# Splitting the states of a selective scan between VectorE and GpSimd: 7 of 16 states get their increments on GpSimd and their decays in PSUM

## The chip, the cores and the metric

The kernel runs on one core of a Trainium2 chip. The metric is the device time of one execution in microseconds; the median of three runs of the kernel before is 1271.03 us (1269.36 to 1272.91).

## The reference, cut to what matters

A token model: patches are embedded, joined with text tokens (16 sequences of 141 tokens, 192 wide), passed through a bidirectional Mamba block and then through a mixture of 8 experts with top 2. The change touches the Mamba block's scan alone, which is computed twice (forward and backward) for 384 channels with 16 states each:

```python
dA = jnp.exp(jnp.einsum('bld,dn->bldn', delta, A))
dBu = jnp.einsum('bld,bln,bld->bldn', delta, Bm, u)
def step(h, inp):
    dA_t, dBu_t, C_t = inp
    h = dA_t * h + dBu_t
    y = jnp.einsum('bdn,bn->bd', h, C_t)
    return (h, y)
```

## The kernel before, in words

Everything is float32. The scan stage is a loop over 8 iterations `it` (4 groups `g` of 4 sequences, 2 directions `d` each). An iteration has 12 steps `k` (`KI`): sequence b = k // 3 of the group, channel block m = k % 3 (128 channels on the partitions). A step lays the 16 states of one sequence side by side in one row of 16 x 141 = 2256 elements (`CW`), state by state, so that one scan instruction runs all of them; the decay at the first time of each state is set to zero (`zero_column`, L1113), which keeps the states apart.

Per step, in order of the data:

- ScalarE, `decay` (L498): 16 activations Exp write the decays `dA`, two buffers in SBUF. It waits for `scan_d` of step k - 2, so it works one step ahead of the scan.
- VectorE, `mult_b` (L1119): the increments `inc` = du x B for all 16 states, from SBUF (`du` in the tile `acts`, B in the tile `bc`, which lies in `work`) into PSUM (banks 0 to 4 of `px`).
- VectorE, `scan` (L1130): one tensor_tensor_scan of 2256 elements, decays from SBUF and increments from PSUM, result `X` in SBUF (three buffers).
- VectorE, `mult_c` (L1142): the C product of the last two states (282 elements), then GpSimd, `mult_c` (L1427): that of the first 14 (`CM`, 1974 elements), in place in `X`. In the last step of all GpSimd has only 6 states (`CM_LAST`).
- TensorE, `sum_states` (L771): the skip term and 16 matmuls with the identity add the states up in `py`, PSUM bank 5 (each is recorded as two instructions, so a step has 2, 4 and 28 of them at L778, L782 and L785). It is written two steps behind the scan.
- VectorE, `finish` (L1160), after every third step: `py` times the gate.

B and C rows of three steps (`bc`, two buffers) come in by `load_chunk` (L308) on SyncE's queue, once VectorE and GpSimd are done with the buffer.

Between these, each engine's order is written out by hand, and the steps of the next iteration's projections are hung into it. VectorE (`group`, L1182) has `conv` (L1099, three instructions, after step 2), `softplus_add` (L1149) and `softplus_mult` (L1154, around the increments after step 9), `finish` at steps 1, 4, 7 and 10 and `add_out` (L1168) at 4 and 5. ScalarE (`group`, L576) does `decay(k)` and then extras of step k (`early_steps` L529, `late_steps` L543): a copy and eight `conv_taps` at 0, two copies and a tap at 1, a copy each at 2 and 3, `silu_u` (L452) at 5, `copy_dbl` and `copy_dt` at 6 to 8, two activations of 1692 elements at 8, one at 9, `copy_z` at 9 to 11 and `silu_z` at 11; the activations at 5, 9 and 11 need another table and the decays behind them need theirs again. TensorE (`group`, L891) puts `proj_u`, `conv`, `out_proj`, `xproj`, `dt_proj` and `proj_z` before and after `sum_states(k - 2)`. The last iteration has no next one; it carries the layer norm and the router instead (`last_steps`, `last_inputs`).

All semaphores count up; `need(eng, sem, v)` waits where v is above zero.

Of the kernel before, what the change touches and what calls it, by code (L numbers as in the profile page):

```python
# [18 lines left out]
ALU = mybir.AluOpType  # L19
# [15 lines left out]
MD = DI // 128  # L35
# [4 lines left out]
CM = 14  # L40
CM_LAST = 6
# [6 lines left out]
CW = NS * L  # L48
PADL = L + 6
# [33 lines left out]
def fusion_kernel(nc, a, out):  # L83
    ctx = ExitStack()
    with ctx:
# [36 lines left out]
        dA = dAf.rearrange("p (s n) -> p s n", s=2)  # L122
# [67 lines left out]
        inc = px[:, 0:5, :].rearrange("p a n -> p (a n)")[:, 0:CW]  # L190
# [27 lines left out]
        zero_col = sem("zero_col")  # L218
# [20 lines left out]
        PARTS = ((0, 80), (80, TP))  # L239

# [24 lines left out]
        def by_pool(it, k, last):  # L265

            return CM_LAST if last and k == KI - 1 else CM

# [7 lines left out]
        def _(sp):  # L276
# [31 lines left out]
            def load_chunk(g, d, b):  # L308
                it, s = 2 * g + d, b % 2
                need(sp, dbu_d, KI * it + MD * (b - 2) + MD)  # L310
                apart(sp)
                need(sp, hc_vec, KI * it + MD * (b - 2) + MD)
# [67 lines left out]
            sp.wait_ge(hc_vec, KI * (2 * NG - 1) + 3 * MD)  # L380
# [24 lines left out]
        def _(act):  # L405
# [92 lines left out]
            def decay(it, s, d, k):  # L498

                b, m = k // MD, k % MD  # L500
                if k == 0:
                    act.wait_ge(delta_d, it + 1)
                need(act, scan_d, KI * it + k - 1)
                rows = dA[:, k % 2, :].rearrange("p (n t) -> p n t", n=NS)
                t0, t1 = (1, L) if d == 0 else (0, L - 1)
                for n in range(NS):
                    last = nc.scalar.activation(rows[:, n, t0:t1], delta[:, s, m, b * L + t0:b * L + t1], ACT.Exp,  # L507
                                                scale=negA[:, d, m, n:n + 1])
                last.then_inc(dA_rdy, 1)

# [153 lines left out]
        def _(pe):  # L664
# [106 lines left out]
            def sum_states(it, d, k, last=False):  # L771

                b, m = k // MD, k % MD
                cm = by_pool(it, k, last)
# [5 lines left out]
                pe.wait_ge(hc_vec, KI * it + k + 1)  # L780
                for n in range(cm, NS):
                    nc.tensor.matmul(dst, ident[:, :], X[:, k % 3, n * L:(n + 1) * L], start=False, stop=False, skip_group_check=True)  # L782
                pe.wait_ge(hc_pool, KI * it + k + 1)
                for n in range(cm):
                    end = nc.tensor.matmul(dst, ident[:, :], X[:, k % 3, n * L:(n + 1) * L],  # L785
                                           start=False, stop=(n == cm - 1), skip_group_check=True)
# [227 lines left out]
        def _(dve):  # L1014
# [96 lines left out]
            by_state = lambda x: x.rearrange("p (n t) -> p n t", n=NS)  # L1111

            def zero_column(it, d, k):  # L1113
# [3 lines left out]
                nc.vector.memset(by_state(dA[:, k, :])[:, :, t0:t0 + 1], 0.0).then_inc(zero_col, 1)  # L1117

            def mult_b(it, s, k):  # L1119

                b, m = k // MD, k % MD
                if k == 0:
                    dve.wait_ge(du_d, it + 1)
                if m == 0:
                    dve.wait_ge(bc_ld[b % 2], 64 * it + 32 * (b // 2) + 32)
                need(dve, scan_d, KI * it + k)
                nc.vector.tensor_tensor(by_state(inc), du[:, s, m, b * L:(b + 1) * L].unsqueeze(1).to_broadcast([128, NS, L]),  # L1127
                                        by_state(bc[:, b % 2, 0, :]), ALU.mult).then_inc(dbu_d, 1)

            def scan(it, d, k):  # L1130
# [3 lines left out]
                need(dve, y_mm, KI * it + k - 2)  # L1134
                dve.wait_ge(dA_rdy, KI * it + k + 1)
                dve.wait_ge(dbu_d, KI * it + k + 1)
                x, dec, add = X[:, k % 3, :], dA[:, k % 2, :], inc
                if d == 1:
                    x, dec, add = x[:, ::-1], dec[:, ::-1], add[:, ::-1]
                nc.vector.tensor_tensor_scan(x, dec, add, 0.0, ALU.mult, ALU.add).then_inc(scan_d, 1)  # L1140

            def mult_c(it, k, last):  # L1142

                o = by_pool(it, k, last) * L
                x = X[:, k % 3, o:]
                dve.wait_ge(scan_d, KI * it + k + 1)
                nc.vector.tensor_tensor(x, x, bc[:, k // MD % 2, 1, o:], ALU.mult).then_inc(hc_vec, 1)  # L1147
# [34 lines left out]
            def group(g, first, last):  # L1182
                for d in range(2):
# [3 lines left out]
                    for k in range(KI):  # L1187
                        scan(it, d, k)
# [12 lines left out]
                        if not more and k == 2:  # L1201
                            reciprocal_root(5, TP, 0, 3 * GTILES)
                            dve.wait_ge(dA_rdy, KI * it)
# [12 lines left out]
                        mult_c(it, k, not more)  # L1216
# [12 lines left out]
            softplus_add(0, 0)  # L1229
# [270 lines left out]
```

## Time and profile before

| | us |
|---|---|
| median of three runs | 1271.03 |
| the profiled execution | 1269.42 |
| its span | 1267.5 |

The profiled execution lies 1.6 us under the median and 1.9 us over its own span. The scan stage runs from about 85 to 958 us. Before it come loads, the embedding and the first projections, behind it routing and the experts. In the profile, lines named DVE are VectorE, ACT ScalarE, POOL GpSimd, PE TensorE's matmuls. A row of the timeline has the start, the duration (both in us), the engine, the line, the operation, the output and inputs by tile name with shapes, and in brackets how long the engine had been idle before and who released it. A row that stands for several instructions has their count behind the x.

### The profile page before, as it was taken

What the parts mean: (1) busy time and instruction counts of PE and PEld (TensorE: products, weight loads), DVE (VectorE), ACT (ScalarE), POOL (GpSimd) and SP (SyncE); (2) the same over time, 40 slices, a digit from 0 to 9 for tenths busy, and PEclk for the clock granted to TensorE, in tenths of its full rate; (3) what the DMA queues carried; (4) which work ended last, traced back from release to release, by engine and by line L of the source; (5) the groups of instructions that cost most, each with busy time, mean ns of one, the idle gap of its engine ahead of it and who ended that gap; (6) DMA issues with size and microseconds to landing.
All of it is one profiled execution on the core that took longest, in us unless ns stands there. A gap on an engine that the chain in (4) does not pass through costs nothing. (4 is left out here: it accounts for less than half of the span.)

```text
span 1267.5 us, 18512 instructions
## 1 busy us (share of the span) xinstructions
PE 1036.4 (82%) x6422; PEld 933.5 (74%) x6422; DVE 1020.9 (81%) x938; ACT 779.6 (62%) x2092; POOL 583.4 (46%) x275
## 2 busy tenths in 40 slices
PE   3869879887898988888789898857998279999994
PEld 3747668877877867777787786757887179999884
DVE  1778999999989999899999999999875855555552
ACT  0387996688599779669867976974660023333331
POOL 0004544545455454545444454544431356666663
PEclk9867989988998989899898899878879579999998
DMA  7140422133222232222332123322324712222223
GB/s 205 43 152 1 148 75 74 73 101 121 74 76 74 85 138 74 75 73 76 106 114 76 74 74 112 111 73 79 122 82 124 191 27 38 38 39 35 38 38 77
DMA packets 40498, 107.91 MB, mean 85 GB/s; under 512 B 9411, under 2 KB 27802, under 8 KB 32202
## 3 DMA queue, kind: packets, MB, share of 16 engines
q1 hardware_dynamic: 30766, 97.33, 23.4%
q0 software_dynamic: 8256, 8.64, 4.7%
q10 hardware_dynamic: 1403, 1.01, 0.3%
q8 instruction: 42, 0.69, 0.2%
q14 instruction: 31, 0.25, 0.1%
HBM read 97.74 MB, written 10.17 MB: 85 GB/s over the span
## 5 line engine op out<-in xcount | busy, mean ns | idle before, releaser
L1434 POOL TENSOR_TENSOR work<-work 128x1974 f32<-128x1974 f32 x96 | 417.8, 4352 | 540.2 <-DVE work L1147 540.2
L1140 DVE TENSOR_TENSOR_SCAN work<-work,px 128x2256 f32<-128x2256 f32 x96 | 465.2, 4846 | 25.9 <-ACT work L507 22.4
L507 ACT ACTIVATE work<-acts,negA 128x140 f32<-128x140 f32 x1536 | 474.0, 399 | 19.1 <-DVE work L1140 18.8
L785 PE MATMUL px<-work,ident 128*128 128x141 f32 x2672 | 371.3, 300 | 5.2 <-POOL work L1434 5.2
L785 PEld LDWEIGHTS px<-work,ident 128*128 128x128 f32 x2672 | 364.7, 206 | 6.5 <-POOL work L1434 6.0
L1127 DVE TENSOR_TENSOR px<-acts,work 128x2256 f32<-128x2256 f32 x96 | 241.1, 2511 | 3.0
L698 PE MATMUL pg<-xT,work 96*128 (+1 forms) x368 | 117.6, 471 | 39.6 <-ACT upad L427 16.8
L698 PEld LDWEIGHTS pg<-xT,work 96*128 96x128 f32 x368 | 76.6, 218 | 65.5 <-issue 47.3
L1418 POOL DMA_INDIRECT sums<-acts,xp_w x43 | 87.9, 2043 | 44.8 <-POOL xp_w L1410 34.9
L652 ACT ACTIVATE acts<-pg,acts 128x128 f32<-128x128 f32 x132 | 38.9, 365 | 108.2 <-PE pg L991 108.2
L982 PE MATMUL px<-acts 128*128 128x192 f32 x516 | 92.2, 328 | 0.0
L778 PE MATMUL px<-acts,diagD 128*128 128x141 f32 x192 | 49.8, 347 | 44.4 <-DVE acts L1165 44.4
L778 PEld LDWEIGHTS px<-acts,diagD 128*128 128x128 f32 x192 | 39.6, 226 | 63.0 <-DVE acts L1165 50.7
L652 ACT ACTIVATE acts<-px,acts 128x128 f32<-128x128 f32 x126 | 37.2, 365 | 76.3 <-PE px L991 76.3
L982 PEld LDWEIGHTS px<-acts 128*128 128x128 f32 x516 | 82.3, 190 | 1.6 <-ACT acts L652 0.3
L766 PE MATMUL pg<-out_w,acts 128*94 128x192 f32 x276 | 59.5, 381 | 27.9 <-DVE h L1174 27.9
L782 PE MATMUL px<-work,ident 128*128 128x141 f32 x400 | 78.3, 329 | 0.0
L766 PEld LDWEIGHTS pg<-out_w,acts 128*94 128x94 f32 x276 | 52.2, 193 | 32.0 <-DVE h L1174 29.3
L1357 DVE COPY acts<-work 96x1536 f32 x43 | 41.8, 973 | 40.0 <-DVE acts L1374 38.6
L782 PEld LDWEIGHTS px<-work,ident 128*128 128x128 f32 x400 | 68.7, 231 | 0.0
L991 PE MATMUL pg<-acts 96*128 96x128 f32 x528 | 64.4, 280 | 0.5 <-DVE acts L1365 0.5
L991 PEld LDWEIGHTS pg<-acts 96*128 96x128 f32 x528 | 63.6, 196 | 0.9 <-DVE acts L1365 0.9
(162 smaller groups left out, 1140.4 us busy)
## 6 DMA issues: line engine op xcount, KB each, us to landing
work<-bc_rows SPq DMA_DIRECT2D x64, 1128.0 KB, 8.4
work<-in_W2b SPq DMA_DIRECT2D x8, 579.0 KB, 10.5
work<-in_W1T SPq DMA_DIRECT2D x8, 576.0 KB, 10.2
work<-in_patches SPq DMA_DIRECT2D x1, 2304.0 KB, 16.5
out<-sums SPq DMA_DIRECT2D x1, 1692.0 KB, 7.0
sums<-h SPq DMA_DIRECT2D x1, 1440.0 KB
normalised<-acts SPq DMA_DIRECT2D x2, 480.0 KB
work<-in_patches SPq DMA_DIRECT2D x1, 768.0 KB, 8.0
```

The costliest lines, as they stand in the source:

```text
L507: last = nc.scalar.activation(rows[:, n, t0:t1], delta[:, s, m, b * L + t0:b * L + t1], ACT.Exp, scale=negA[:, d, m, n:n + 1])
L698: last = nc.tensor.matmul(dst[:, half, 0:HG], in_w[0:KD, d, c, 128 * m:128 * (m + 1)], xT[0:KD, c, bass.ds(g * GT + half * HG, HG)], start ...
L766: last = nc.tensor.matmul(dst[0:TP, o // 2, D * (o % 2):D * (o % 2) + D], us[:, d, m, TP * j:TP * (j + 1)], out_w[:, d, m, :], start=(m == ...
L778: nc.tensor.matmul(dst, diagD[:, d, m, :], us[:, d, m, b * L:(b + 1) * L], start=(m == 0), stop=False, skip_group_check=True)
L782: nc.tensor.matmul(dst, ident[:, :], X[:, k % 3, n * L:(n + 1) * L], start=False, stop=False, skip_group_check=True)
L785: end = nc.tensor.matmul(dst, ident[:, :], X[:, k % 3, n * L:(n + 1) * L], start=False, stop=(n == cm - 1), skip_group_check=True)
L982: last = nc.tensor.matmul(px[:, 2 + s % 2, 0:D], mid[:, s % 2, f, :], w2[s % 2][:, D * f:D * (f + 1)], start=(f == 0), stop=(f == FM - 1))
L991: last = nc.tensor.matmul(pair[s % 2][:, 2 * f // FM, ST * (f % (FM // 2)):ST * (f % (FM // 2) + 1)], w1[s % 2][0:KD, c, 128 * f:128 * (f ...
L1127: nc.vector.tensor_tensor(by_state(inc), du[:, s, m, b * L:(b + 1) * L].unsqueeze(1).to_broadcast([128, NS, L]), by_state(bc[:, b % 2, 0, ...
L1140: nc.vector.tensor_tensor_scan(x, dec, add, 0.0, ALU.mult, ALU.add).then_inc(scan_d, 1)
L1418: pool.indirect_dma_start(acc, bass.IndirectOffsetOnAxis(to_now[:, s:s + 1], 0), ye[:, s], None, compute_op=ALU.add).then_inc(ye_st[s], 16)
L1434: nc.gpsimd.tensor_tensor(x, x, bc[:, b % 2, 1, 0:o], ALU.mult).then_inc(hc_pool, 1)
```

## The change

States 0 to 6 (`NP` = 7, `PW` = 987 elements) go a way of their own; states 7 to 15 (`DW` = 1269 elements) keep theirs.

- GpSimd computes the increments of the 7 (`inc_p`, two buffers in SBUF), two steps ahead, and the C products of all 16, in two instructions: after the first scan for the 7, after the second for the 9. Its order in a step is C product of 7, increments of 7 for step k + 2, C product of 9.
- ScalarE writes the decays of the 9 first, into SBUF (two buffers), then those of the 7 into PSUM (`dA_p`, banks 3 and 4, one buffer). The latter wait for the first scan of step k - 1 (`scan_p`).
- VectorE runs two scans per step: first the 7 (decays PSUM, increments SBUF), then the 9 (decays SBUF, increments PSUM). Between them it copies the next step's du into PSUM (`drive`), and its own increments, 9 states, then take `drive` instead of `du`. Its C product is gone but for the 9 states of the last step of all.
- TensorE adds the 7 first, then the 9. `load_chunk` no longer waits for VectorE's C product.

The diff, cut to its core:

```diff
+NP = 7
+PW = NP * L
+DW = CW - PW
-        dA = dAf.rearrange("p (s n) -> p s n", s=2)
+        dA = dAf[:, 0:2 * DW].rearrange("p (s n) -> p s n", s=2)
+        inc_p = dAf[:, 2 * DW:].rearrange("p (s n) -> p s n", s=2)
-        inc = px[:, 0:5, :].rearrange("p a n -> p (a n)")[:, 0:CW]
+        inc = px[:, 0:3, :].rearrange("p a n -> p (a n)")[:, 0:DW]
+        drive = px[:, 2, DW - 2 * 512:DW - 2 * 512 + L]
+        dA_p = px[:, 3:5, :].rearrange("p a n -> p (a n)")[:, 0:PW]
...
# ScalarE, decay
+                step = delta[:, s, m, b * L + t0:b * L + t1]
+                rows = by_state(dA[:, k % 2, :])
+                for n in range(NP, NS):
+                    last = nc.scalar.activation(rows[:, n - NP, t0:t1], step, ACT.Exp, scale=negA[:, d, m, n:n + 1])
                 last.then_inc(dA_rdy, 1)
+                if k == 0:
+                    act.wait_ge(zero_col, 2 * it + 1)
+                else:
+                    act.wait_ge(scan_p, KI * it + k)
+                rows = by_state(dA_p)
+                for n in range(NP):
+                    last = nc.scalar.activation(rows[:, n, t0:t1], step, ACT.Exp, scale=negA[:, d, m, n:n + 1])
+                last.then_inc(dAp_rdy, 1)
...
# TensorE, sum_states
+                pe.wait_ge(hc_p, KI * it + k + 1)
+                for n in range(NS):
+                    if n == NP and final(k, last):
+                        pe.wait_ge(hc_vec, 1)
+                    elif n == NP:
+                        pe.wait_ge(hc_pool, KI * it + k + 1)
...
# VectorE
+            def copy_drive(it, s, k):
                 b, m = k // MD, k % MD
                 if k == 0:
                     dve.wait_ge(du_d, it + 1)
+                need(dve, dbu_d, KI * it + k)
+                nc.vector.tensor_copy(drive, du[:, s, m, b * L:(b + 1) * L]).then_inc(drive_cp, 1)
+            def mult_b(it, s, k):
+                dve.wait_ge(drive_cp, KI * it + k + 1)
...
+                nc.vector.tensor_tensor(by_state(inc), drive.unsqueeze(1).to_broadcast([128, NS - NP, L]),
+                                        by_state(bc[:, b % 2, 0, PW:]), ALU.mult).then_inc(dbu_d, 1)
+            def scan_pool_states(it, d, k):
+                need(dve, y_mm, KI * it + k - 2)
+                dve.wait_ge(bp_d, KI * it + k + 1)
+                dve.wait_ge(dAp_rdy, KI * it + k + 1)
+                scan_part(X[:, k % 3, 0:PW], dA_p, inc_p[:, k % 2, :], d).then_inc(scan_p, 1)
+            def scan_own_states(it, d, k):
...
+                scan_part(X[:, k % 3, PW:], dA[:, k % 2, :], inc, d).then_inc(scan_d, 1)
...
-                        scan(it, d, k)
+                        scan_pool_states(it, d, k)
+                        if k + 1 < KI:
+                            copy_drive(it, d, k + 1)
+                        elif more:
+                            copy_drive(it + 1, e, 0)
+                        scan_own_states(it, d, k)
...
-                        mult_c(it, k, not more)
+                        if final(k, not more):
+                            mult_c(it, k)
...
# GpSimd
+            def mult_b(it, s, k):
...
+                need(pool, scan_p, KI * it + k - 1)
+                nc.gpsimd.tensor_tensor(by_state(inc_p[:, k % 2, :]), du[:, s, m, b * L:(b + 1) * L].unsqueeze(1).to_broadcast([128, NP, L]),
+                                        by_state(bc[:, b % 2, 0, 0:PW]), ALU.mult).then_inc(bp_d, 1)
...
                     for k in range(KI):
+                        pool.wait_ge(scan_p, KI * it + k + 1)
+                        mult_c(k, slice(0, PW)).then_inc(hc_p, 1)
+                        if k + 2 < KI:
+                            mult_b(it, d, k + 2)
+                        elif more:
+                            mult_b(it + 1, 1 - d, k + 2 - KI)
+                        if not final(k, not more):
+                            pool.wait_ge(scan_d, KI * it + k + 1)
+                            mult_c(k, slice(PW, CW)).then_inc(hc_pool, 1)
```

## Rows read from the trace of the kernel before

**Rows 1.** Page, busy time of each engine over the whole span.

```profile
PE 1036.4 (82%) x6422; PEld 933.5 (74%) x6422; DVE 1020.9 (81%) x938; ACT 779.6 (62%) x2092; POOL 583.4 (46%) x275
```

**Rows 2.** Windows, one iteration: start:end, length, busy us of PE, PEld, DVE, ACT, POOL, then PEclk, DMA share, GB/s.

```profile
409.00:514.70 105.70, 89.22 (x535) 79.30 (x535) 100.65 (x50) 83.02 (x219) 52.61 (x12) 0.92 0.26 89
```

**Rows 3.** Timeline, the first scans of the first and of the last iteration.

```profile
90.60 4.85 DVE L1140 TENSOR_TENSOR_SCAN work<-work,px 128x2256 f32<-128x2256 f32 x1 [1.90 <-ACT work L507]
...
835.61 4.85 DVE L1140 TENSOR_TENSOR_SCAN work<-work,px 128x2256 f32<-128x2256 f32 x1
```

**Rows 4.** Timeline, steps 0 and 1 of one iteration, VectorE, ScalarE's decays, GpSimd.

```profile
409.02 4.85 DVE L1140 TENSOR_TENSOR_SCAN work<-work,px 128x2256 f32<-128x2256 f32 x1
...
409.48 4.93 ACT L507 ACTIVATE work<-acts,negA 128x140 f32<-128x140 f32 x16
...
413.90 2.52 DVE L1127 TENSOR_TENSOR px<-acts,work 128x2256 f32<-128x2256 f32 x1
...
416.33 0.44 DVE L1147 TENSOR_TENSOR work<-work 128x282 f32<-128x282 f32 x1
416.69 4.84 DVE L1140 TENSOR_TENSOR_SCAN work<-work,px 128x2256 f32<-128x2256 f32 x1
416.85 4.37 POOL L1434 TENSOR_TENSOR work<-work 128x1974 f32<-128x1974 f32 x1 [3.29 <-DVE work L1147]
```

**Rows 5.** Waits from 210 to 850 us (six iterations): total us, times, longest.

```profile
DVE acts L1165 <- PE px L785: 18.8, 12, 4.8
...
DVE work L1140 <- ACT work L507: 14.4, 6, 2.5
```

**Rows 6.** Other sizes: groups by line and form (busy us, mean ns), then GpSimd's timeline.

```profile
L1301 DVE TENSOR_TENSOR_SCAN upad<-upad 94x24 f32<-94x24 f32 x8 | 1.0, 194 | 0.0
...
L1147 DVE TENSOR_TENSOR work<-work 128x1410 f32<-128x1410 f32 x1 | 1.6, 1628 | 0.0
...
950.07 4.38 POOL L1434 TENSOR_TENSOR work<-work 128x1974 f32<-128x1974 f32 x1 [12.39 <-DVE work L1147]
956.50 1.98 POOL L1434 TENSOR_TENSOR work<-work 128x846 f32<-128x846 f32 x1 [2.05 <-DVE work L1147]
```

**Rows 7.** Timeline behind the scan stage, VectorE beside GpSimd while routing tables are built.

```profile
1000.23 0.68 DVE L1330 TENSOR_TENSOR acts<-acts,upad 94x516 bf16<-94x516 bf16 x1
1000.84 1.75 DVE L1328 TENSOR_TENSOR xT<-acts,upad 94x1536 bf16<-94x1536 bf16 x1
1001.00 3.36 POOL L250 TENSOR_TENSOR acts<-acts 94x1032 bf16<-94x1032 bf16 x1 [42.52 <-DVE acts L1330]
1002.51 2.40 DVE L1330 TENSOR_TENSOR acts<-acts,upad 94x516 bf16<-94x516 bf16 x1
```

**Rows 8.** VectorE's groups with two SBUF inputs that are hung into the scan stage.

```profile
L1108 DVE SCALAR_TENSOR_TENSOR acts<-upad,conv_w,acts 128x564 f32<-128x564 f32 x24 | 19.3, 804 | 0.6
...
L1152 DVE SCALAR_TENSOR_TENSOR acts<-acts 128x1692 f32<-128x1692 f32 x8 | 15.2, 1899 | 1.5 <-ACT acts L496 1.5
```

**Rows 9.** ScalarE's extras and TensorE's projections: timeline of steps 0 and 5, one group.

```profile
404.51 2.06 PE L698 MATMUL pg<-xT,work 96*128 x8
...
407.14 2.43 ACT L444 ACTIVATE diag_conv<-ident,conv_w 128x128 f32<-128x128 f32 x8
...
450.39 3.87 PE L766 MATMUL pg<-out_w,acts 128*94 128x192 f32 x12 [3.56 <-DVE h L1174]
...
454.36 1.28 ACT L457 ACT_TABLE_LOAD   x1 [8.06 <-PE pg L766]
...
463.56 4.85 DVE L1140 TENSOR_TENSOR_SCAN work<-work,px 128x2256 f32<-128x2256 f32 x1 [2.45 <-ACT work L507]
...
L491 ACT ACTIVATE acts<-acts 128x1692 f32<-128x1692 f32 x5 | 8.1, 1615 | 0.2
```

**Rows 10.** TensorE's projection at the start of the stage, and the page's loads of B and C.

```profile
91.14 4.10 PE L698 MATMUL pg<-xT,work 96*128 96x282 f32 x8 [6.14 <-issue]
...
work<-bc_rows SPq DMA_DIRECT2D x64, 1128.0 KB, 8.4
```

More of the change, by code:

```diff
@@ L263, in score_cols, with final @@
             return pg[0:TP, n // 4, 2 * D + 3 * NE * (n % 4):2 * D + 3 * NE * (n % 4 + 1)]
-        def by_pool(it, k, last):
-            return CM_LAST if last and k == KI - 1 else CM
+        def final(k, last):
+            return last and k == KI - 1
         def of_batch(x, b):
@@ L779, in sum_states @@
                                  start=(m == 0), stop=False, skip_group_check=True)
[L780 to L784, printed above, removed]
+                pe.wait_ge(hc_p, KI * it + k + 1)
[4 more added lines that the diff above has]
+                        pe.wait_ge(hc_pool, KI * it + k + 1)
                     end = nc.tensor.matmul(dst, ident[:, :], X[:, k % 3, n * L:(n + 1) * L],
-                                           start=False, stop=(n == cm - 1), skip_group_check=True)
+                                           start=False, stop=(n == NS - 1), skip_group_check=True)
                 end.then_inc(y_mm, 1)
@@ L1116, in zero_column @@
                 need(dve, scan_d, KI * it + k - 1)
-                nc.vector.memset(by_state(dA[:, k, :])[:, :, t0:t0 + 1], 0.0).then_inc(zero_col, 1)
-            def mult_b(it, s, k):
+                last = nc.vector.memset(by_state(dA[:, k, :])[:, :, t0:t0 + 1], 0.0)
+                if k == 0:
+                    need(dve, scan_p, KI * it)
+                    last = nc.vector.memset(by_state(dA_p)[:, :, t0:t0 + 1], 0.0)
+                last.then_inc(zero_col, 1)
+            def copy_drive(it, s, k):
                 b, m = k // MD, k % MD
@@ L1424, in tiles, with mult_c @@
                     scatter(i, i * UN + s, s)
-            def mult_c(it, k, last):
-                b, o = k // MD, by_pool(it, k, last) * L
-                if k % MD == 0:
-                    pool.wait_ge(bc_ld[b % 2], 64 * it + 32 * (b // 2) + 32)
-                pool.wait_ge(hc_vec, KI * it + k + 1)
-                x = X[:, k % 3, 0:o]
-                nc.gpsimd.tensor_tensor(x, x, bc[:, b % 2, 1, 0:o], ALU.mult).then_inc(hc_pool, 1)
+            def mult_b(it, s, k):
+                b, m = k // MD, k % MD
+                if k == 0:
+                    pool.wait_ge(du_d, it + 1)
+                if m == 0:
+                    pool.wait_ge(bc_ld[b % 2], 64 * it + 32 * (b // 2) + 32)
+                need(pool, scan_p, KI * it + k - 1)
+                nc.gpsimd.tensor_tensor(by_state(inc_p[:, k % 2, :]), du[:, s, m, b * L:(b + 1) * L].unsqueeze(1).to_broadcast([128, NP, L]),
+                                        by_state(bc[:, b % 2, 0, 0:PW]), ALU.mult).then_inc(bp_d, 1)
+            def mult_c(k, part):
+                x = X[:, k % 3, part]
+                return nc.gpsimd.tensor_tensor(x, x, bc[:, k // MD % 2, 1, part], ALU.mult)
             def group(g, last):
                 for d in range(2):
+                    it, more = 2 * g + d, d == 0 or not last
                     for k in range(KI):
-                        mult_c(2 * g + d, k, last and d == 1)
+                        pool.wait_ge(scan_p, KI * it + k + 1)
[7 more added lines that the diff above has]
+                            mult_c(k, slice(PW, CW)).then_inc(hc_pool, 1)
+            mult_b(0, 0, 0)
+            mult_b(0, 0, 1)
             group(0, False)
```

39 lines of the change are left out of this document (14 added, 25 removed).

## Prediction

> **What bounds the kernel now.** I read the page's busy times first: no engine is full over the span [rows 1], so a stage has to be looked at. The windows of one iteration of the scan stage show VectorE busy 100.65 of 105.70 us, TensorE 89.22, ScalarE 83.02, GpSimd 52.61 [rows 2]. The timeline gives the step: 7.67 us from scan to scan where nothing is hung in (409.02 to 416.69 with a memset of 0.07), made of 4.85 + 2.52 + 0.44 with starts overlapping by about 0.08 where nothing is waited for; GpSimd starts 0.16 us behind the scan, ends inside it and then idles 3.29 us [rows 4]. The view of waits says that VectorE's idle time is 5.5 us an iteration: 18.8 / 6 for TensorE's sums and 14.4 / 6 for the decays of step 6 [rows 5]. Seven iterations lie between the first scan at 90.60 and that of the last iteration at 835.61, 106.4 us each [rows 3]. So an iteration is 12 x 7.67 = 92.0, extras of 9.0 on VectorE, and 5.5 of waits. VectorE sets the time; ScalarE and TensorE have 15 to 20% left, which matters below.
>
> **VectorE's work, part by part.** A scan costs 4846 ns for 2256 elements and 194 for 24 [rows 4, 6], so 2.084 ns an element and 144 fixed: 2.20 us for 987 elements, 2.79 for 1269. The product costs 2.52 for 2256; the slope from 282 (0.44) to 1410 elements (1.63) is 1.05 ns, with 0.15 fixed [rows 4, 6], so 1.48 for 1269. The copy of 141 elements isn't in the trace; a product of its size would be 0.30, I take 0.29; the bounds are 0.15 and 0.44 (the 282 row). Less the overlaps of starts the new step is 2.12 + 0.21 + 2.83 + 1.40 = 6.56. The saving is 1.11 us a step, 13.3 an iteration, if nothing else were late. The copy's bounds are worth 1.8 us an iteration either way.
>
> **GpSimd's work.** 1974 elements take 4.38 and 846 take 1.98 with VectorE idle [rows 6]: 2.13 ns an element, 0.18 fixed. The three instructions are 2.28 + 2.28 + 2.88 = 7.44 us a step, 89.3 an iteration, three times 0.05 for semaphores on top. That broadcasting du costs more isn't seen: a broadcast product ran 1.77 us for 1032 elements (bf16) [rows 7], counted from the end of the VectorE instruction that held it up. If its whole 3.36 were the rate, it would be 3.2 us per increment and 8.4 a step.
>
> **What GpSimd and VectorE do to each other.** Now they hardly overlap outside the scan, which takes one input from PSUM and is 4.85 with and without GpSimd beside it (the one at 90.60 had none) [rows 3, 4]. The other case: a VectorE product with two SBUF inputs takes 0.68 us alone and 2.40 when it is issued while GpSimd works, ending 0.55 behind it; and GpSimd's instruction, issued 0.16 behind a VectorE product of 1.75 us, ends 1.77 behind that one [rows 7]. I read: the two exclude each other, whoever waits goes next. GpSimd will be busy 90% of the time, and the extras with two SBUF inputs pay. Conv's three taps of 0.80 [rows 8] come after the increments of step 2: the first waits 0.2, GpSimd's C product of 9 (2.88) goes in behind it, then taps two and three: +3.2 us. softplus_add and softplus_mult (1.9 each) [rows 8] each meet a running GpSimd instruction with about 1.6 and 1.5 us left: +3.1. Together +6.3 an iteration, bounds 0 and 13 (a full 2.88 for four or five of them).
>
> **What is late next: ScalarE.** Sixteen decays take 4.93 us, 0.308 each [rows 4]: 2.77 for the 9, 2.16 for the 7. The total is unchanged, but the 7 have one buffer. They can start only when the first scan of the step before has ended, so ScalarE runs 4.5 us ahead at most, and everything queued behind (extras, the next 9) moves back with them. From the end of scan_p(k - 1) it has 7.09 us plus the extras of step k before the decays of step k + 1 are complete, and 2 x 6.56 - 2.2 = 10.9 to do it: extras over 3.8 us stall VectorE. I walked through one iteration with the durations above:
> - Step 0: copy 0.64, taps 2.43 [rows 9], 2.77, 2.16 make 8.00 behind scan_p(0)'s start; VectorE was ready at 6.6: 1.4 lost.
> - Step 1: copy_u(1) (8.6) lets TensorE project (2.06 at speed, 4.10 after idling [rows 9, 10]; I take 2.9), then sum_states(11) of the iteration before (5.0), done at 16.6; finish waits from 13.2 to 16.9: 3.7 lost.
> - Step 5: finish and add_out at step 4, out_proj 3 us (3.87 in the trace), silu_u with a table load 2.9, the table back 1.28, decays 4.93. The trace's chain is the same and ends in a wait of 2.45 before the scan [rows 9]; with VectorE faster and the same chain 4.0 is lost.
> - Step 8: a copy and two activations of 1.61 [rows 9] are 3.95: 1.6 lost; step 11: 0.4.
> Sum 11.1 against 5.5 now, +5.6. Bounds: nothing on top of the 5.5, and 2.16 more at each of the six places where ScalarE releases somebody, +13 on my figure. I take the walk, since all its durations have rows; only the writes of 0.308 are now into PSUM, for which there is no row.
>
> The Trainium skill (ScalarE: Activation LUTs, Step-by-step) says that ScalarE writes to PSUM faster than to SBUF. [...]
>
> **The other queues.** A load of B and C lands 8.4 us after its issue (median) [rows 10], its second half is issued 0.5 later; GpSimd asks for the next chunk 7.4 + 2.3 us behind the product that freed the buffer, and later than that wherever VectorE is late. I cost it at nothing; its cover is 0.7 us, so at slow landings it is up to 1 us four times. SyncE loses one wait. TensorE's sums start with the 7 states; its work is unchanged, behind GpSimd's last product by some 4 us with two steps to go.
>
> **The sum.** An iteration: -13.3 + 6.3 + 5.6 = -1.4 us, seven times -10. The last iteration is held by the router's exchange between TensorE and ScalarE; its last step is now 8.57 us from scan to the end of GpSimd's product (950.07 less 0.16 to 958.48 [rows 6]) and becomes 2.12 + 2.83 + 1.48 = 6.4, -2, and I add -1 for its early steps (bounds 0 and -5). 1269.4 - 13 = 1256.6 on the profiled execution; the median lies 1.6 above it: 1258. The large saving on VectorE is spent on exclusion and on late decays.
>
> **The rivals.**
> - *No exclusion to speak of* (float32 operands or these engines' timing escape it). For: the rows that show it are bf16 only [rows 7], and where VectorE is late anyway GpSimd idles. Against: both directions of waiting are in them. -6.3 x 7 = -44, 1214; with quicker decays down to 1207. Chance 0.19.
> - *TensorE and ScalarE answer late* (the slower side). Place: steps 1 and 5. TensorE now idles 6 us before proj_u(2), and behind such idle time the same eight matmuls took 4.10 us instead of 2.06 [rows 9, 10]. +1.2 for the projection, +1.1 for the sum, +1 for out_proj is +3.4 an iteration: 1282. It decides from 1.9 us more per iteration than I reckoned, which takes up the 13 us of the sum over seven iterations. GpSimd at 8.4 a step (102 with semaphores, + 6.2 of exclusion) gives an iteration of 108 and 1281; the two partly together reach 1300. Chance 0.28.
> - *The place of the operand counts, not the number*: VectorE's second operand comes from SBUF in scan_p and in its new product, from PSUM in the scan that today runs undisturbed. If that second one goes by what it shares with GpSimd, 2.20 + 1.48 more exclude each step: 7.44 + 3.7 = 11.1, 12 times, + 6.2 = 140 an iteration, about 1530. The change would then not do what it says. No row has such an instruction beside GpSimd. Chance 0.07.
>
> The Trainium skill (SBUF — State Buffer, Who interferes with whom) counts inputs: only two in SBUF (or a 2-port mode) contend with GpSimd, and the one who started first holds on for the whole instruction. The trace agrees for two inputs (2.40 against 0.68) and for one as the first operand (4.85 both ways).
>
> **How the numbers follow.** The forecast case has 0.46; its own range is 1243 to 1274. 0.3% (3.8 us) is about what a measurement of this kernel can tell from no change. Faster: 0.33 of the forecast case and 0.19 of the first rival, 0.52. Same: 0.07 of the forecast case, 0.07 of the second rival, 0.14. Slower: 0.06, 0.21 and 0.07, 0.34. The range reaches from the first rival's lower end, 1207, to the second's upper one, 1300; the third is left out.
>
> **What would show it.** Right: scans of 2.20 and 2.79 us, a product of 1.48, GpSimd at 2.28 and 2.88 with longer records (4 to 5 us) only at conv and softplus; conv's taps above 0.80 in the mean; scan_p waiting for ScalarE at steps 0, 5 and 8, finish waiting some 3.7 us at step 1; a period of 105 us. Wrong: VectorE's extras at their old durations (first rival), TensorE's eight matmuls near 4 us each time at step 1 (second), scan_p or the product stretched at every step (third), or scan_p waiting for GpSimd's increments, for which I see no reason while a step averages over 7.6 us.

## The result and the profile after

| | median us | lowest to highest | ratio, 95% interval |
|---|---|---|---|
| before | 1270.95 | 1269.36 to 1272.91 | |
| after | 1277.28 | 1276.28 to 1278.97 | 1.005, 1.0032 to 1.0069 |

The change makes the kernel slower by 0.5%, where 1258 was forecast. The time lies inside the range, on the wrong side of no change. The profiled span is 1274.7 us, 7.2 more than before.

The page of the kernel after, busy times and the groups of the change (busy us, mean ns of one, idle time before and who ended it); the first line answers to [rows 1]:

```profile
PE 1041.9 (82%) x6422; PEld 939.1 (74%) x6422; DVE 955.6 (75%) x1043; ACT 780.2 (61%) x2092; POOL 856.7 (67%) x466
...
L1154 DVE TENSOR_TENSOR_SCAN work<-work,px 128x1269 f32<-128x1269 f32 x96 | 267.1, 2782 | 0.0
L1154 DVE TENSOR_TENSOR_SCAN work<-px,work 128x987 f32<-128x987 f32 x96 | 211.8, 2206 | 72.5 <-ACT px L519 67.1
L1471 POOL TENSOR_TENSOR work<-acts,work 128x987 f32<-128x987 f32 x96 | 202.0, 2105 | 87.1 <-DVE acts L1186 87.1
L519 ACT ACTIVATE px<-acts,negA 128x140 f32<-128x140 f32 x672 | 209.3, 363 | 39.1 <-DVE work L1154 38.6
...
L1147 DVE TENSOR_TENSOR px<-px,work 128x1269 f32<-128x1269 f32 x96 | 142.3, 1482 | 4.8
```

VectorE does 65 us less, GpSimd 273 more, and the span still grows: VectorE's new instructions are as short as forecast, and the scan of the 7 now waits (72.5 us over the whole run).

Groups by line and form of the kernel after, VectorE, 200 to 850 us (six iterations); the first and third line answer to [rows 8]:

```profile
L1119 DVE SCALAR_TENSOR_TENSOR acts<-upad,conv_w,acts 128x564 f32<-128x564 f32 x18 | 30.6, 1698 | 0.4
L1138 DVE COPY px<-acts 128x141 f32<-128x141 f32 x72 | 20.6, 286 | 0.0
L1180 DVE SCALAR_TENSOR_TENSOR acts<-acts 128x1692 f32<-128x1692 f32 x6 | 20.1, 3356 | 0.0
L1186 DVE TENSOR_TENSOR acts<-acts 128x1692 f32<-128x1692 f32 x6 | 19.3, 3222 | 0.0
```

Conv's taps take 1698 ns where they took 804, the softplus pair 3356 and 3222 where the same six iterations of the kernel before have 1896 and 1916 (the prediction took 1.9 us each [rows 8]). Nothing else on VectorE is stretched in these six iterations: (1.698 - 0.804) x 3 + 1.46 + 1.31 = 5.45 us an iteration.

The view of waits of the kernel after, VectorE alone, the six iterations from 200 to 846.6 us (total, times, longest), beside [rows 5]:

```profile
DVE work L1154 <- ACT px L519: 48.7, 25, 5.3
DVE acts L1193 <- PE px L796: 41.0, 12, 5.1
```

That is 8.1 + 6.8 = 15.0 us an iteration, where it was 5.5. The timeline of VectorE shows where, in the stretch of one iteration's length from 405.00 (step 11 of one iteration) to 512.7 us (step 10 of the next):

```profile
412.54 2.21 DVE L1154 TENSOR_TENSOR_SCAN work<-px,work 128x987 f32<-128x987 f32 x1 [0.86 <-ACT px L519]
...
420.24 2.21 DVE L1154 TENSOR_TENSOR_SCAN work<-px,work 128x987 f32<-128x987 f32 x1 [1.00 <-ACT px L519]
...
430.44 0.60 DVE L1193 TENSOR_TENSOR acts<-px,acts 128x423 f32<-128x423 f32 x1 [5.09 <-PE px L796]
...
438.97 5.17 DVE L1119 SCALAR_TENSOR_TENSOR acts<-upad,conv_w,acts 128x564 f32<-128x564 f32 x3
444.06 2.21 DVE L1154 TENSOR_TENSOR_SCAN work<-px,work 128x987 f32<-128x987 f32 x1
...
450.67 2.20 DVE L1154 TENSOR_TENSOR_SCAN work<-px,work 128x987 f32<-128x987 f32 x1
...
469.52 2.21 DVE L1154 TENSOR_TENSOR_SCAN work<-px,work 128x987 f32<-128x987 f32 x1 [4.16 <-ACT px L519]
...
484.29 0.60 DVE L1193 TENSOR_TENSOR acts<-px,acts 128x423 f32<-128x423 f32 x1 [3.06 <-PE px L796]
...
494.39 2.21 DVE L1154 TENSOR_TENSOR_SCAN work<-px,work 128x987 f32<-128x987 f32 x1 [1.48 <-ACT px L519]
```

The six waits are 0.9 and 1.0 (before steps 0 and 1), 5.1 (the sums at step 1), 4.2 (before step 6), 3.1 (the sums at step 7) and 1.5 (before step 9). The two for sums have one cause on TensorE: a projection that waits for a copy of ScalarE stands in its order ahead of the sums. Its timeline and ScalarE's, around step 1 and step 7:

```profile
420.81 4.05 PE L709 MATMUL pg<-xT,work 96*128 x8 [3.11 <-ACT upad L430]
...
424.90 0.64 ACT L430 ACTIVATE upad<-pg 128x564 f32<-128x564 f32 x1 [4.24 <-PE pg L709]
425.13 5.28 PE L796 MATMUL px<-work,ident 128*128 128x141 f32 x32
...
475.45 2.24 PE L766 MATMUL pg<-dbl,dt_w 12*128 12x282 f32 x4 [1.89 <-ACT acts L486]
...
478.25 6.00 PE L796 MATMUL px<-work,ident 128*128 128x141 f32 x32
```

`proj_u(2)` waits for ScalarE to copy the projection before it out of PSUM, and `sum_states(11)`, whose last product GpSimd had ended at 414.64, stands behind it. After 3.11 us of idle time the eight matmuls take 4.05 us, and the granted clock of that stretch was 0.51, TensorE's lower level of 1.2 GHz. The same eight took 4.10, 4.10, 2.14, 3.70 and 4.10 us in the other iterations from 200 to 850, each behind 2.5 to 3.4 us of idle time. Windows of the kernel after, columns as in [rows 2]:

```profile
420.80:424.90 4.10, 4.09 (x10) 3.02 (x11) 4.10 (x3) 0.00 (x0) 3.54 (x3) 0.51 0.58 244
478.00:486.00 8.00, 8.00 (x43) 7.38 (x43) 4.94 (x5) 5.82 (x18) 8.00 (x4) 0.73 0.00 1
404.80:512.50 107.70, 92.77 (x546) 82.64 (x544) 91.41 (x62) 83.58 (x224) 86.28 (x36) 0.88 0.26 87
```

At step 7 `dt_proj(1)` waits 1.89 us for ScalarE's `copy_dt`, and the sums behind it run at a granted clock of 0.73 and take 6.00 us. Over the whole iteration ScalarE is busy 78% and TensorE 86%, against 79 and 84 in [rows 2]: their averages hardly move, and the waits lie in single places.

The balance: the first scan comes at 91.91 (1.3 later than in [rows 3]), that of the last iteration at 846.61, so seven iterations take 107.8 us each, 1.4 more than before; the last one is 3 us shorter, and what comes behind the scan stage 0.8. 1.3 + 9.7 - 3.0 - 0.8 = 7.2, by which the span grew. An iteration adds up from the rows: 12 x 6.56 + 9.0 + 5.45 + 15.0 = 108.2, where 107.8 was measured.

### The profile page after: what moved, and what is told of

It reads as the page before. It is cut to its first block and busy times, and to the rows that moved or that the text cites. A ratio compares the mean times of both kernels' runs of the same rounds, so it can differ in the third digit from the quotient of the medians.

```text
span 1274.7 us, 18965 instructions
## 1 busy us (share of the span) xinstructions
PE 1041.9 (82%) x6422; PEld 939.1 (74%) x6422; DVE 955.6 (75%) x1043; ACT 780.2 (61%) x2092; POOL 856.7 (67%) x466
## 5 line engine op out<-in xcount | busy, mean ns | idle before, releaser
L1477 POOL TENSOR_TENSOR work<-work 128x987 f32<-128x987 f32 (+1 forms) x191 | 502.8, 2638 | 180.2 <-DVE work L1154 180.1
L796 PE MATMUL px<-work,ident 128*128 128x141 f32 x3072 | 431.3, 303 | 0.0
L796 PEld LDWEIGHTS px<-work,ident 128*128 128x128 f32 x3072 | 426.3, 210 | 0.0
L511 ACT ACTIVATE work<-acts,negA 128x140 f32<-128x140 f32 x864 | 270.9, 399 | 5.9 <-DVE work L1154 5.7
L1154 DVE TENSOR_TENSOR_SCAN work<-work,px 128x1269 f32<-128x1269 f32 x96 | 267.1, 2782 | 0.0
L1154 DVE TENSOR_TENSOR_SCAN work<-px,work 128x987 f32<-128x987 f32 x96 | 211.8, 2206 | 72.5 <-ACT px L519 67.1
L1471 POOL TENSOR_TENSOR work<-acts,work 128x987 f32<-128x987 f32 x96 | 202.0, 2105 | 87.1 <-DVE acts L1186 87.1
L519 ACT ACTIVATE px<-acts,negA 128x140 f32<-128x140 f32 x672 | 209.3, 363 | 39.1 <-DVE work L1154 38.6
L709 PE MATMUL pg<-xT,work 96*128 (+1 forms) x368 | 120.9, 481 | 46.0 <-ACT upad L430 20.2
L1147 DVE TENSOR_TENSOR px<-px,work 128x1269 f32<-128x1269 f32 x96 | 142.3, 1482 | 4.8
L709 PEld LDWEIGHTS pg<-xT,work 96*128 96x128 f32 x368 | 78.8, 224 | 73.1 <-issue 53.7
L663 ACT ACTIVATE acts<-pg,acts 128x128 f32<-128x128 f32 x132 | 38.8, 365 | 108.2 <-PE pg L1002 108.2
L1441 POOL DMA_INDIRECT acts<-normalised,xp_w x43 | 47.3, 1099 | 35.2 <-POOL xp_w L1438 32.7
```

The lines of the kernel that those rows point to most:

```text
L511: last = nc.scalar.activation(rows[:, n - NP, t0:t1], step, ACT.Exp, scale=negA[:, d, m, n:n + 1])
L519: last = nc.scalar.activation(rows[:, n, t0:t1], step, ACT.Exp, scale=negA[:, d, m, n:n + 1])
L709: last = nc.tensor.matmul(dst[:, half, 0:HG], in_w[0:KD, d, c, 128 * m:128 * (m + 1)], xT[0:KD, c, bass.ds(g * GT + half * HG, HG)], start ...
L1147: nc.vector.tensor_tensor(by_state(inc), drive.unsqueeze(1).to_broadcast([128, NS - NP, L]), by_state(bc[:, b % 2, 0, PW:]), ALU.mult).the ...
L1154: return nc.vector.tensor_tensor_scan(x, dec, add, 0.0, ALU.mult, ALU.add)
L1471: nc.gpsimd.tensor_tensor(by_state(inc_p[:, k % 2, :]), du[:, s, m, b * L:(b + 1) * L].unsqueeze(1).to_broadcast([128, NP, L]), by_state(b ...
```

## The experiments

"Period" is the time from the first scan of the stage to that of the last iteration, divided by seven; "waits" is VectorE's idle time over six iterations, divided by six; both are read from the one execution that was profiled (of e11 the slowest of its four, 1236.53). Edits are against the kernel after unless another is named. The kernel before, beside which each was timed, had 1272.34 us for the first four, 1269.77 for the next four and 1270.41 for the last four.

| | median us | ratio to before | period | waits |
|---|---|---|---|---|
| before | 1270.95 | 1 | 106.4 | 5.5 |
| after | 1277.28 | 1.005 | 107.8 | 15.0 |
| e1_free_buffer | 1278.55 | 1.0034 (0.9997 to 1.0072) | 108.1 | 15.3 |
| e2_pool_yields | 1236.97 | 0.973 (0.9694 to 0.9766) | 102.1 | 14.3 |
| e3_no_drive | 1333.39 | 1.0485 (1.0449 to 1.052) | 115.7 | 7.9 |
| e4_three_states | 1275.9 | 1.0031 (1.0005 to 1.0056) | 107.8 | 9.5 |
| e5_sums_first | 1268.19 | 0.998 (0.9968 to 0.9992) | 106.4 | 13.1 |
| e6_few_decays | 1222.26 | 0.9623 (0.9603 to 0.9642) | 99.5 | 6.9 |
| e7_yields_and_sums_first | 1235.17 | 0.9709 (0.9677 to 0.9741) | 102.0 | 13.7 |
| e8_before_sums_first | 1264.85 | 0.9964 (0.9945 to 0.9982) | 105.2 | 4.1 |
| e9_free_buffer_sums_first | 1272.51 | 0.9997 (0.9969 to 1.0024) | 107.1 | 13.9 |
| e10_silu_between | 1235.45 | 0.9715 (0.9699 to 0.9731) | 101.5 | 13.1 |
| e11_and_taps_moved | 1232.35 | 0.9688 (0.9672 to 0.9705) | 101.6 | 12.4 |
| e12_before_same_order | 1265.07 | 0.9963 (0.9945 to 0.9981) | 105.7 | 3.5 |

**Does the single PSUM buffer hold ScalarE up?** ScalarE writes all 16 decays into the two SBUF buffers (the 7 over rows of the 9), and the scan of the 7 reads constant decays in PSUM, so that no decay waits for a scan of the step before. The results are not those of the reference. ScalarE gets one wait on itself per step, some 0.13 us (2.85 us from the first of the nine to the first of the seven, where it was 2.72). The SBUF decays keep their two buffers, so ScalarE still waits for the second scan of step k - 2.

```diff
-                if k == 0:
-                    act.wait_ge(zero_col, 2 * it + 1)
-                else:
-                    act.wait_ge(scan_p, KI * it + k)
-                rows = by_state(dA_p)
```

> The changed kernel, but the 7 decays no longer go to the one PSUM buffer: ScalarE does the same 16 activations and writes the 7 over rows of the two-buffered SBUF decays, and the first scan reads constant decays from PSUM. The values are wrong; the work of every engine is the same, but for one wait of ScalarE on itself per step (some 0.2 us). Theory A (the single buffer makes ScalarE late, and TensorE's answers behind it): VectorE's waits for ScalarE fall from 8.2 us an iteration to the 2.4 of the kernel before, those for TensorE from 6.8 to about 3, total 1277 - 8 x 9.5 = 1200, at most 1220. Theory B (the waits come from GpSimd's exclusion of VectorE and from sums that start later, not from the buffer): the waits stay above 10 us an iteration and the total above 1260.

Nothing changes: 1278.55, waits of 15.3. The buffer isn't what makes the decays late. ScalarE's own waits for VectorE's scans fall from 4.6 to 1.7 us an iteration, and those for TensorE rise from 17.9 to 19.4 (210 to 850 us). The same with the sums put first (below), where decays are all that VectorE waits for:

> The kernel of e5 (sums first on TensorE) with e1's freed buffer: all 16 decays into the two-buffered SBUF decays, constant decays in the first scan, wrong values. In e5 ScalarE still waits 7 us an iteration for the first scan of the step before. Theory D (ScalarE's amount of work, not the buffer): that wait moves elsewhere, the time is e5's, 1260 to 1270. Theory A revived (the buffer binds once the sums are out of the way): 1268 - 7 x 5 = 1233.

1272.51, waits of 13.9 against 13.1 with the one buffer. The theory that I had written into the prediction falls twice. One of the ten executions took 1257.94 us, as one of the eight of e1 took 1262.63; why is not known, and the medians don't hang on them. ScalarE still waits 5.1 us an iteration for a scan here, all of it in one place, at step 5, right ahead of the `silu_u` for which it then waits 6.6 us for TensorE (460.03 in its timeline), where it would have stood anyway. More than two buffers were not tried.

**What does the exclusion cost?** GpSimd stands back where VectorE has its extras with two SBUF inputs.

```diff
                         mult_c(k, slice(0, PW)).then_inc(hc_p, 1)
+                        if more and k == 9:
+                            pool.wait_ge(du_d, it + 2)
...
+                        if more and k == 2:
+                            pool.wait_ge(conv_d, it + 2)
```

> The changed kernel, with two waits more on GpSimd: it holds its C product of 9 states in step 2 until conv is done, and its increments in step 9 until softplus_mult is done. Nothing else changes, the values are those of the reference. If exclusion of VectorE's two-input extras is on the path, conv's taps go back from 5.1 to 2.4 us together and the softplus pair from 6.6 to 3.8, 5.4 us an iteration: 1277 - 7 x 5.4 = 1239; theory A allows that part of it is taken up by waits for ScalarE at steps 10 and 11, then 1250. If GpSimd's own lateness is what counts (theory B: sums that start later), the added waits cost as much as they bring: 1277 or more.

1236.97, forecast 1239: 40 us less than after, 35 less than the kernel before beside it. Groups by form of this run, 200 to 810 us:

```profile
L1154 DVE TENSOR_TENSOR_SCAN work<-px,work 128x987 f32<-128x987 f32 x72 | 158.9, 2206 | 44.1 <-ACT px L519 41.8 <-POOL work L1471 2.3
...
L1119 DVE SCALAR_TENSOR_TENSOR acts<-upad,conv_w,acts 128x564 f32<-128x564 f32 x18 | 14.4, 803 | 0.4
...
L1186 DVE TENSOR_TENSOR acts<-acts 128x1692 f32<-128x1692 f32 x6 | 11.5, 1912 | 0.0
L1180 DVE SCALAR_TENSOR_TENSOR acts<-acts 128x1692 f32<-128x1692 f32 x6 | 11.4, 1895 | 0.0
...
L1477 POOL TENSOR_TENSOR work<-work 128x1269 f32<-128x1269 f32 x72 | 207.7, 2885 | 15.0 <-DVE acts L1119 15.0
...
L1471 POOL TENSOR_TENSOR work<-acts,work 128x987 f32<-128x987 f32 x71 | 149.9, 2111 | 40.1 <-DVE acts L1186 33.9 <-DMA work<-bc_rows 5.8
```

The extras are back at the durations of [rows 8], the waits stay (14.3), and 12 x 6.56 + 9.0 + 14.3 = 102.0 is the measured period. GpSimd pays with 49 us of idle time in six iterations, which hardly anybody waits for: 2.3 us.

**Does the number of SBUF inputs decide?** VectorE's product takes du from SBUF again; the copy is still made.

```diff
-                nc.vector.tensor_tensor(by_state(inc), drive.unsqueeze(1).to_broadcast([128, NS - NP, L]),
+                nc.vector.tensor_tensor(by_state(inc), du[:, s, m, b * L:(b + 1) * L].unsqueeze(1).to_broadcast([128, NS - NP, L]),
```

> The changed kernel, but VectorE's product of 9 states reads du from SBUF again (two SBUF inputs) in place of its copy in PSUM; the copy is still made, so the step has the same instructions. If two SBUF inputs exclude GpSimd, the product's record grows from 1.48 us by the rest of a GpSimd instruction, 1 to 2.8 us, in nearly every step: 1277 + 96 x 1 to 96 x 2.8, so 1370 to 1540. If the exclusion seen at conv and softplus has another cause than the number of SBUF inputs: 1277.

1333.39: slower, as the exclusion has it, but by 56 us where I had expected 93 or more. Groups by form, 200 to 900 us:

```profile
L1147 DVE TENSOR_TENSOR px<-acts,work 128x1269 f32<-128x1269 f32 x73 | 200.1, 2741 | 3.5
...
L1477 POOL TENSOR_TENSOR work<-work 128x1269 f32<-128x1269 f32 x73 | 293.3, 4017 | 0.0
```

The product goes from 1482 to 2741 ns, 1.26 us a step or 15.1 an iteration, but 7.1 of these fill what was waiting before (15.0 to 7.9), so the period grows by 7.9. The mechanism was right, and I hadn't taken off the waits. The exclusion runs both ways: GpSimd's product takes 4017 ns where it takes 2885 undisturbed. The copy of 286 ns a step saves 56 us.

**Does the number of states matter?** `NP` = 3 instead of 7.

> The changed kernel with 3 states instead of 7 on the new way (increments take four PSUM banks, the 3 decays one). VectorE's product grows by 4 states, 0.59 us a step, the single buffer holds ScalarE back by 0.92 us instead of 2.16. Theory A: VectorE's waits for ScalarE fall by more than half, from 8.2 to under 4 us an iteration, those for TensorE from 6.8 by 2 or more; against 7.1 us more of products (some of which hide in former waits) the total is 1255 to 1275. Theory B: the waits stay, as GpSimd's longest instruction grows from 2.88 to 4.1 us and excludes for longer: 1290 to 1330.

1275.9 and the same period of 107.8. A step of VectorE becomes 0.58 us longer (scans of 1028 and 3956 ns, product 2069), 7.0 an iteration. Its extras give 1.7 of it back: conv's taps (1421 ns) and softplus_mult (3836) still run into GpSimd's longer product of 4208 ns, softplus_add (1895) no longer does. That leaves 5.3 more of work, and the waits shrink by 5.5. The time lies between what the two theories had forecast and decides neither, but it says that what the split takes from VectorE between 3 and 7 states comes back as waiting.

**Are the sums' waits TensorE's order?** `proj_u(2)` at step 1 and `dt_proj(1)` at step 7 go behind `sum_states`.

```diff
-                if k == 1 and not late:
+                if k == 1 and late:
                     proj_u(*n, 2)
...
-                if k == 7 and not late:
+                if k == 7 and late:
                     dt_proj(*n, 1)
```

> The changed kernel with two of TensorE's steps swapped: at step 1 proj_u(2) and at step 7 dt_proj(1) come behind sum_states(k - 2) and no longer ahead of it. Both wait for a copy of ScalarE that stands behind the decays. With the single buffer out as the cause, theory C is that VectorE waits because exchanges between TensorE and ScalarE stand ahead of the sums that finish needs: VectorE's waits for TensorE fall from 6.8 us an iteration to under 2.5, 1277 - 7 x 4.5 = 1245, the range 1235 to 1255. Theory D (ScalarE has too much to do; any wait removed at finish comes back as a wait for decays): VectorE's waits for ScalarE grow by what those for TensorE lose, 1270 or more.

> Both changes that keep the values: GpSimd gives way at conv and softplus, and the sums go first on TensorE at steps 1 and 7. Theory C: the two are independent, 1237 - 7 x 4.5 = 1206, the range 1195 to 1220. Theory D: with GpSimd out of the way ScalarE is the bound, 1230 or more.

VectorE's waits from 200 to 838.4 us (sums first), then from 200 to 811.8 us (sums first and GpSimd standing back):

```profile
DVE work L1154 <- ACT px L519: 78.8, 37, 5.3
```

```profile
DVE work L1154 <- ACT px L519: 80.8, 35, 5.3
DVE work L1154 <- PE px L796: 1.5, 1, 1.5
```

The 41.0 us for sums are gone, and 30 of them are back as waits for decays. It is worth 9 us alone (1268.19) and nothing that can be told apart beside the other edit (1235.17 against 1236.97, the intervals overlap). The kernel before gains 5 us by it, as the next run says:

> The kernel before with the same swap on TensorE. There VectorE waits 3.1 us an iteration for the sums, nearly all at steps 1 and 7. Theory C: these go, 1272 - 7 x 2.5 = 1254. Theory D: 1265 to 1272, as the decays of step 6 are waited for anyway.

1264.85, waits of 4.1 instead of 5.5. In all three runs the time is within 2 us of what theory D allowed, and 11 us or more away from theory C's.

**Is it ScalarE's amount of work?** Of the 7 decays in PSUM only one is computed, except in a first step that fills the buffer; the others keep old values.

```diff
-                for n in range(NP):
+                for n in range(NP if begins(it) and k == 0 else 1):
```

> The changed kernel, but ScalarE computes one of the 7 decays in PSUM instead of all (the others keep the values of the first step): 1.85 us less of ScalarE per step, the waits as they are. The values are wrong. Theory D: VectorE's waits for ScalarE go from 8.2 us an iteration to under 2, those for TensorE lose 2 or more as its partners answer sooner, 1277 - 7 x 8 = 1221 or less. Theory C alone (order, not volume): the waits for ScalarE at step 6, behind silu_u, stay as they are but for the 1.85 of one step, so 1277 - 7 x 4 = 1249 or more.

1222.26, 55 us less than after, close to theory D's 1221; the waits for decays, at 3.5 us an iteration, stay above the 2 that it had forecast. The results are not those of the reference. VectorE's waits from 200 to 797 us:

```profile
DVE work L1154 <- ACT px L519: 20.9, 7, 3.5
DVE acts L1193 <- PE px L796: 20.6, 10, 3.0
```

Six decays less a step are 6 x 0.31 x 12 = 22 us less of ScalarE an iteration; the waits fall from 15.0 to 6.9, and these 8.1 are all but 0.2 of what the period falls by. Both kinds of wait halve, those for TensorE too: from 200 to 800 us TensorE's own waits for ScalarE ahead of its projections at L709 fall from 29.4 to 6.3 us.

That doesn't make ScalarE full. Of the 107.7 us in the window above it is idle for 24.1. Its waits in the kernel after, 210 to 850 us (six iterations):

```profile
ACT L460 <- PE pg L777: 33.5, 6, 6.3
...
ACT acts L453 <- PE pg L742: 28.7, 12, 3.0
ACT acts L486 <- PE pg L766: 24.7, 12, 2.4
ACT px L519 <- DVE work L1154: 23.6, 18, 2.3
ACT upad L430 <- PE pg L709: 20.5, 6, 4.3
...
ACT work L511 <- DVE work L1154: 4.2, 6, 0.7
```

It stands 17.9 us an iteration behind TensorE's answers and 4.6 behind VectorE's scans. So the run shows that the decays' amount counts; it doesn't show that the amount alone does.

**Or only where ScalarE's extras stand?** On top of the two edits together, `silu_u` goes from step 5 between the two groups of decays of step 6; then conv's taps go from step 0 to step 4 of the iteration before as well.

```diff
                 last.then_inc(dA_rdy, 1)
+                if k == 6 and more:
+                    silu_u(it + 1, 1 - d)
...
+                        if k == 4 and not last:
+                            conv_taps(it + 2, d)
```

> The kernel of e7 (both changes that keep the values) with silu_u of step 5 put behind the 9 SBUF decays of step 6: ScalarE fills the 5.5 to 6.3 us in which it waits for out_proj with 2.8 us of decays. No work is added or taken away. Theory D: VectorE's wait of 5.0 us before the first scan of step 6 falls to about 2.2, 1235 - 7 x 2.8 = 1215, the range 1210 to 1222. If the wait at step 6 only hides one behind it (theory E: another chain is as long), 1230 or more.

> e10's kernel with the eight conv_taps of 2.43 us moved from step 0 to step 4 of the iteration before, where ScalarE waits for out_proj. Theory D: the waits for decays at steps 1 and 2 shrink by up to 2.4 us an iteration, 1215 - 7 x 2 = 1201, the range 1195 to 1210. If steps 0 to 2 are held by TensorE's projections and not by ScalarE: no difference to e10.

1235.45 where 1215 was forecast: theory D misses, and the time is theory E's. VectorE's waits for decays in two timelines, with both edits and then with `silu_u` moved as well:

```profile
415.57 2.21 DVE L1154 TENSOR_TENSOR_SCAN work<-px,work 128x987 f32<-128x987 f32 x1 [2.23 <-ACT px L519]
450.93 2.21 DVE L1154 TENSOR_TENSOR_SCAN work<-px,work 128x987 f32<-128x987 f32 x1 [5.04 <-ACT px L519]
465.23 2.21 DVE L1154 TENSOR_TENSOR_SCAN work<-px,work 128x987 f32<-128x987 f32 x1 [0.71 <-ACT px L519]
```

```profile
413.86 2.21 DVE L1154 TENSOR_TENSOR_SCAN work<-px,work 128x987 f32<-128x987 f32 x1 [3.59 <-ACT px L521]
446.22 2.21 DVE L1154 TENSOR_TENSOR_SCAN work<-px,work 128x987 f32<-128x987 f32 x1 [2.03 <-ACT px L521]
463.53 2.21 DVE L1154 TENSOR_TENSOR_SCAN work<-px,work 128x987 f32<-128x987 f32 x1 [3.73 <-ACT px L521]
```

The wait of 5.04 shrinks to 2.03, and the next one grows from 0.71 to 3.73: in front of the decays of step 8 ScalarE now waits for TensorE's `dt_proj`, as its timeline in the latter run has it:

```profile
457.88 0.73 ACT L486 ACTIVATE acts<-pg,chan 128x564 f32<-128x564 f32 x1 [4.71 <-PE pg L766]
```

Moving the taps too gives 1232.35 where 1201 was forecast, with waits of 12.4: the lowest time of all kernels here with the reference's results, though its interval overlaps those of the others without exclusion.

The same three order changes on the kernel before, without the split:

> The kernel before with the same three changes of order (sums first, silu_u behind the decays of step 6, conv_taps at step 4), so without the split of the states. VectorE waits 5.5 us an iteration there, and can save no more than that: 1270 - 7 x 4.5 = 1238, the range 1230 to 1250. Theory D says that the split pays once ScalarE's work is placed in its gaps: e11 is then below this kernel by 25 us or more.

1265.07 where 1238 was forecast: the waits fall from 5.5 to 3.5 only. (`silu_u` comes behind all 16 decays of step 6 here, since they aren't in two groups.) e11 lies 33 us below it, as theory D had asked. So of the 38 us between the kernel before and the best one here, 5 are the order's, and 33 come from the split once GpSimd stands back.

## Why the prediction was wrong, point by point

- **VectorE's new step.** Right: scans of 2.206 and 2.782 us, product of 1.482 and copy of 0.286 where 2.20, 2.79, 1.48 and 0.29 were forecast. From scan to scan it is 6.61 us where nothing is hung in (444.06 to 450.67), forecast 6.56; 13.3 us an iteration were saved.
- **GpSimd's work.** Right, a little too dear: increments of 2.105 us where 2.28 was taken, C products of 2.278 and, undisturbed (e2), 2.885 for 2.28 and 2.88.
- **Exclusion.** Right in kind and nearly in size: 5.45 us an iteration where 6.3 was forecast, and shown by undoing it (e2, -40 us) and by spreading it (e3, +56 us). Its first rival, no exclusion, would have given 1214 and is out. The third, the place of the operand, is out as well: the scans with one input in PSUM, in either place, are not stretched (2197 to 2215 and 2774 to 2790 ns over all 96 of each), nor is the product with its first input there.
- **What is late next: the step that failed.** The walk gave 11.1 us of waits an iteration; they measured 15.0, and 15.7 in the iteration shown. Of the 4.6 missing there, most is a place not walked at all, the sums at step 7 (3.1) behind `dt_proj(1)`, which in turn waits for ScalarE's `copy_dt`. The sums at step 1 add 1.4 (5.1 instead of 3.7), where TensorE's eight matmuls took 4.05 us and I had taken 2.9. The waits for decays came out near their figures: by place, before steps 0, 1, 6 and 9, they are 0.9, 1.0, 4.2 and 1.5 against 0.4, 1.4, 4.0 and 1.6. The place at step 7 could be seen in the kernel before: [rows 5] have 12 waits for sums in six iterations, two an iteration, and the one at step 7 is short there:

```profile
476.75 0.60 DVE L1165 TENSOR_TENSOR acts<-px,acts 128x423 f32<-128x423 f32 x1 [0.68 <-PE px L785]
```

The reason that I gave, the one buffer of the 7 decays, is wrong: two runs without it wait as long. The terms of the walk didn't use it either; they add up durations of ScalarE and TensorE, and so most of them held without it. What the runs show in its place is an exchange between two engines in a fixed order: VectorE's waits halve when ScalarE has 22 us less to do (e6, 6.9), and they move to other places and hardly shrink when the same work is put in another order (15.0 to 13.1 in e5; 14.3 to 13.7, 13.1 and 12.4 in e7, e10 and e11).

- **The sum.** Forecast 105.0 us an iteration, measured 107.8; 2.8 x 7 = 20 us is the whole of the error of 19. It is 3.9 more of waits, less 0.85 of exclusion that didn't come. -13.3 + 5.45 + 9.5 comes to +1.6, where the forecast had -1.4 and +1.4 was measured. So the sign of the result hung on the waits. The last iteration gave 3 us, as forecast, and the first scan came 1.3 us later, which I had at nothing. In the view of waits VectorE waits nowhere for B and C.
- **The rivals.** The second one, TensorE and ScalarE answering late at 1282, came nearest, and its +1.2 for the projection is in the iteration shown almost to the tenth, behind 3.1 us of idle time and not the 6 that it names. It named steps 1 and 5; the other late place was step 7, so its 1282 is near for a reason that is right in part. It decided, as written, from 1.9 us an iteration above the sum; 2.8 was the distance.

On the rule of who interferes with whom, the Trainium skill (SBUF — State Buffer, Who interferes with whom) counts VectorE's SBUF inputs. This case agrees at four places: two inputs in SBUF stretch (804 to 1698 ns, 1482 to 2741 ns), one doesn't (2.206 and 2.782 us with GpSimd busy 80% of the iteration).

**What stays open.** How the remaining 12 us of waits in e11 split into ScalarE's plain amount and the length of its exchanges with TensorE, TensorE's lower clock in them included. e6 takes away work that lies inside these exchanges too, so it doesn't part the two, no order was found that shows one of them alone, and no run made TensorE's side shorter.

## What to carry to other kernels

Before moving work off the fullest engine, write down for every other engine what it must deliver per step, and walk all places where two of them exchange data in turn, not only those that wait today: here a saving of 13.3 us met 9.5 of waits on engines that were 78 and 86% busy on average, beside 5.45 of exclusion. Where VectorE and GpSimd exclude each other, the few instructions with two SBUF inputs are worth a wait on the engine that has time: two waits on GpSimd turned +0.5% into -2.7%. When a reordering makes a wait vanish, look at the period before believing it: here 30 of 41 us came back at the next exchange. The count in a view of waits tells how many places there are; one that is short today is a place to walk too.

## What the runs showed of the hardware

- A tensor_scalar with a single tensor input from SBUF and its output in SBUF also stood still beside GpSimd. In the last iteration the norm's 18 instructions took 9.26 us, where they took 5.3 before the change. The timeline of the kernel after, VectorE and then GpSimd:

```profile
871.38 9.26 DVE L1207 TENSOR_SCALAR acts<-h,mean,rstd 94x192 f32<-94x192 f32 x18
880.55 1.48 DVE L1147 TENSOR_TENSOR px<-px,work 128x1269 f32<-128x1269 f32 x1
```

```profile
870.91 2.13 POOL L1471 TENSOR_TENSOR work<-acts,work 128x987 f32<-128x987 f32 x1
873.00 2.89 POOL L1477 TENSOR_TENSOR work<-work 128x1269 f32<-128x1269 f32 x1
```

GpSimd's two instructions are of their usual length, and the longest instruction of L1207 has 2927 ns where the median is 372, so VectorE was the one that waited. The Trainium skill (SBUF — State Buffer, Who interferes with whom) says that tensor_scalar can enter a mode that takes the shared ports with one input; these rows agree, and no experiment here was made on it. The copy into PSUM isn't stretched (280 to 309 ns over all 96).

- ScalarE's activations of 140 elements have records of 363 ns into PSUM and 399 into SBUF, but follow each other at the same distance: seven in 2.18 us and nine in 2.82, 0.31 each. Writing into PSUM freed next to no time on ScalarE: seven into SBUF take 2.23 (e1).
- GpSimd's product with a broadcast operand was no dearer than the one in place: 2105 ns against 2278 for 987 elements.
